# A new order of calls on all engines of a four-layer graph network kernel

**Trace summary.** One profiled execution on the slowest core, in us unless ns is written; L12 is line 12 of the kernel. 1 busy time (PEld: TensorE's weight loads), 2 busy tenths in 40 slices (PEclk: granted clock), 3 DMA queues, 4 the chain that ended last, 5 costly groups with the idle time before them and its releaser, 6 DMA issues.

```text
span 224.8 us, 6525 instructions; the slowest of 8 cores (223.7 to 224.8 us)
## 1 busy us (share of the span) xinstructions
PE 213.4 (95%) x2335; PEld 181.6 (81%) x2335; DVE 185.3 (82%) x501; ACT 191.1 (85%) x724; POOL 145.8 (65%) x162
## 2 busy tenths in 40 slices
PE   6897999999999999999999999999999999989991
PEld 2595988987897999898988899799988889868740
DVE  1452697887999598879989989999999999889995
ACT  4579999999999999799989999899969889977211
POOL 3037773665678368759478648957674757869742
PEclk9999999999999999999999999999999999999998
DMA  6991521010101010010100100010000000010112
GB/s 128 311 284 63 100 89 51 0 46 5 50 1 47 3 49 3 3 47 3 50 0 4 48 3 0 3 47 4 0 4 37 13 0 3 1 51 0 50 48 93
DMA packets 5072, 9.80 MB, mean 44 GB/s; under 512 B 560, under 2 KB 944, under 8 KB 5040
## 3 DMA queue, kind: packets, MB, share of 16 engines
q1 hardware_dynamic: 5040, 9.38, 14.4%
HBM read 7.28 MB, written 2.10 MB: 42 GB/s over the span
## 4 chain that ended last, share of the span: by engine, by line
PE 59%; ACT 15%; POOL 8%; DVE 7%; issue 5%; DMA 3%; SPq 1%; POOLq 0%; DVEq 0%
PE ring L380 13%; PE ring L433 10%; ACT probs L794 9%; PE ring L458 9%; PE scores L423 7%; PE ring L396 6%; PE ring L446 5%; POOL probs L1426 4%; PE scores L409 3%; PE ring L520 3%; DMA adj<-in_adj 3%; ACT pT L808 3%; PE ring L361 1%; DVE neg_max L1058 1%; PE scores L483 1%
## 5 line engine op out<-in xcount | busy, mean ns | idle before, releaser
L1426 POOL TENSOR_TENSOR probs<-probs,inv_denom 128x512 f32<-128x512 f32 x64 | 65.7, 1045 | 50.0 <-DVE inv_denom L1064 49.8
L794 ACT ACTIVATE probs<-scores,neg_max 128x128 f32<-128x128 f32 x256 | 94.9, 444 | 1.6 <-DVE neg_max L1058 1.6
L794 ACT ACTIVATION_READ_ACCUMULATOR probs<-scores,neg_max 128x1 f32 x256 | 72.1, 282 | 0.0
L1058 DVE TENSOR_REDUCE neg_max<-scores 128x4 f32<-128x512 f32 x64 | 40.7, 683 | 8.1 <-PE scores L423 7.9
L808 ACT COPY pT<-ring 128x512 f32<-128x512 f32 x64 | 37.2, 648 | 8.6 <-PE ring L433 8.6
L433 PE MATMUL ring<-ident,probs 128*128 128x128 f32 x256 | 35.2, 277 | 1.7 <-POOL probs L1426 1.6
L433 PEld LDWEIGHTS ring<-ident,probs 128*128 128x128 f32 x256 | 28.2, 140 | 6.3 <-issue 2.5
L423 PEld LDWEIGHTS scores<-kT,qT 32*128 32x128 f32 x512 | 16.7, 186 | 4.9 <-issue 4.7
L423 PE MATMUL scores<-kT,qT 32*128 32x128 f32 x512 | 19.8, 284 | 0.2 <-ACT kT L779 0.2
L446 PE MATMUL ring<-pT,v 128*32 128x128 f32 x512 | 19.3, 279 | 0.2 <-ACT pT L808 0.2
L446 PEld LDWEIGHTS ring<-pT,v 128*32 128x32 f32 x512 | 11.9, 109 | 5.9 <-ACT pT L808 2.4
(11 more groups left out here) (157 smaller groups left out, 581.9 us busy)
## 6 DMA issues: line engine op xcount, KB each, us to landing
x_turned<-in_x_turned SPq DMA_DIRECT2D x8, 256.0 KB, 3.6
x_in_A<-in_x SPq DMA_DIRECT2D x8, 256.0 KB, 3.2
out<-result SPq DMA_DIRECT2D x7, 256.0 KB, 2.0
stage_A<-in_w_A SPq DMA_DIRECT2D x4, 256.0 KB, 5.7
stage_B<-in_w_B SPq DMA_DIRECT2D x2, 512.0 KB, 9.2
later_rows<-in_later_rows SPq DMA_DIRECT2D x1, 388.0 KB, 10.8
first_rows<-in_first_rows SPq DMA_DIRECT2D x1, 256.0 KB, 7.5
stage_conv<-in_w_conv SPq DMA_DIRECT2D x1, 256.0 KB, 10.8
```

Of the source, the lines that this page charges most:

```text
L794: last = nc.scalar.activation(probs[s][:, b, h, :], scores[g][:, slot * P:(slot + 1) * P], ACT.Exp, bias=neg_max[s][:, g, slot:slot + 1], ...
L1058: nc.vector.tensor_reduce(neg_max[u % 2][:, g, :], scores[g][:].rearrange("p (n k) -> p n k", k=P), AX_X, ALU.max, negate=True).then_inc(m ...
L1426: tt(probs_, probs_, by, ALU.mult).then_inc(probs_ready[b * FC + c], 1)
```

**Old kernel.**

| quantity | value |
|---|---|
| time, median of 3 runs | 226.72 us (226.68 to 227.96) |
| span of the profiled execution, slowest core | 224.8 us (cores 223.7 to 224.8) |
| TensorE matmul busy | 213.4 us, 95% |
| VectorE busy | 185.3 us, 82% |
| ScalarE busy | 191.1 us, 85% |
| GpSimd busy | 145.8 us, 65% |
| matmul busy in 20 us windows, from 20 to 200 us | 19.75, 19.51, 20.00, 20.00, 20.00, 19.94, 20.00, 19.77, 19.43 |
| VectorE busy in the same windows | 14.88, 16.25, 16.86, 17.33, 18.25, 18.63, 18.34, 18.50, 18.36 |
| granted TensorE clock, mean by core | 0.992 to 0.998 |
| longest wait in total | GpSimd's `probs` for VectorE's `inv_denom`, 49.8 us in 27 waits |

**Computes.**

```python
x = layernorm(x + L0(x))    # attention, 8 heads of 32, mask adj == 0 -> -inf, w_proj, then o + LN(o)*gamma + beta
x = layernorm(x + L1(x))    # attention, 8 heads, biases on q, k, v and the output, mask (1 - adj) * -1e9
x = layernorm(x + L2(x))    # (D^-1/2 adj D^-1/2) @ (x @ weight) + bias
x = layernorm(x + L3(x))    # A = adj @ x, C = adj @ x + b; max over n of relu(A[:, :, None, n] + (C - A)[:, :, n, None])
```

**Modification.** No instruction is added, removed or altered. The lists of calls of TensorE, ScalarE, VectorE and GpSimd get another order in prologue, body and epilogue; SyncE's list stays. In the body some calls also move to another step: the output product of an A unit from `u - 1` to `u - 2`, `mix` from `u - 2` to `u - 3`, `convolve` from `u - 3` to `u - 4`, the final norm from `u - 6` to `u - 7`, while the statistics of the last layer go from `u - 5` to `u - 4` and the next unit's `save_q` and all exponentials of an A unit move one step earlier. The core of the diff (TensorE's body and epilogue, and parts of VectorE's and GpSimd's):

```diff
...
             def step(u):
+                if is_unit(u - 3, "B"): mix(u - 3)
+                if is_unit(u - 2, "A"): output(u - 2)
+                if is_unit(u - 2, "B"): probs_transpose(u - 2, 2)
+                if is_unit(u - 5, "B"): pool_product(u - 5)
+                if is_unit(u - 4, "B"): convolve(u - 4)
+                if is_unit(u, "A"): project(u, 1, "k")
                 if is_unit(u, "B"): project(u, 0, "q")
-                if is_unit(u, "A"): project(u, 1, "k")
+                if is_unit(u - 2, "B"): values(u - 2)
                 if is_unit(u, "B"): project(u, 1, "k")
-                if is_unit(u - 5, "B"): pool_product(u - 5)
...
-                if is_unit(u - 2, "B"): mix(u - 2)
-                if is_unit(u, "A"): project_v(u)
                 if is_unit(u + 1, "A"): project(u + 1, 0, "q")
-                if is_unit(u - 3, "B"): convolve(u - 3)
-                if is_unit(u - 1, "A"): output(u - 1)
-                if is_unit(u - 1, "B"): values(u - 1)
...
             values(last_unit - 1)
+            pool_product(last_unit - 4)
             mix(last_unit - 2)
             output(last_unit - 1)
+            project_v(last_unit)
+            probs_transpose(last_unit, 1)
             convolve(last_unit - 2)
-            probs_transpose(last_unit, 1)
             keep_warm(1)
             probs_transpose(last_unit, 0)
-            pool_product(last_unit - 4)
+            mix(last_unit - 1)
+            values(last_unit)
+            convolve(last_unit - 1)
+            probs_transpose(last_unit, 2)
+            output(last_unit)
+            probs_transpose(last_unit, 3)
             keep_warm(1)
...
```

VectorE's epilogue:

```diff
...
             normalise_c(last_unit - 1)
+            pool_terms(last_unit - 2)
             normalise_b(last_unit)
             statistics("B", last_unit, 1)
-            pool_terms(last_unit - 2)
+            pool_centre(last_unit - 2)
             statistics("D", last_unit - 1)
             normalise_b(last_unit, 1)
...
```

GpSimd's epilogue:

```diff
...
             inverse_root("B", last_unit - 1)
             scale_probs(last_unit, 1, 0)
-            scale_probs(last_unit, 1, 1)
             inverse_root("C", last_unit - 2)
             inverse_root("D", last_unit - 4)
             residual_c(last_unit - 1)
+            scale_probs(last_unit, 1, 1)
             save_pool_lo(last_unit - 2)
...
```

More of the change, by code:

```diff
@@ L574, in _ @@
             values(0)
+            project(2, 1, "k")
+            output(0)
             project(2, 0, "q")
-            output(0)
             project_v(1)
-            project(2, 1, "k")
-            fold_bias()
+            probs_transpose(1, 1)
+            probs_transpose(1, 0)
             score_mask(2)
-            probs_transpose(1, 1)
             score(2, 0)
@@ L632, in _ @@
             project(last_unit - 1, 0, "q")
+            mix(last_unit - 4)
+            output(last_unit - 3)
             project(last_unit - 1, 1, "k")
+            probs_transpose(last_unit - 2, 0)
+            probs_transpose(last_unit - 2, 1)
             convolve(last_unit - 4)
             score_mask(last_unit - 1)
-            probs_transpose(last_unit - 2, 0)
             score(last_unit - 1, 0)
+            score(last_unit - 1, 2)
             score(last_unit - 1, 1)
-            score(last_unit - 1, 2)
             score(last_unit - 1, 3)
+            probs_transpose(last_unit - 2, 3)
+            project_v(last_unit - 1)
             probs_transpose(last_unit - 2, 2)
-            probs_transpose(last_unit - 2, 1)
-            probs_transpose(last_unit - 2, 3)
+            transpose_input(last_unit)
             values(last_unit - 2)
             pool_product(9)
-            transpose_input(last_unit)
-            project_v(last_unit - 1)
+            project(last_unit, 1, "k")
             output(last_unit - 2)
             project(last_unit, 0, "q")
-            project(last_unit, 1, "k")
+            probs_transpose(last_unit - 1, 1)
             score_mask(last_unit)
-            probs_transpose(last_unit - 1, 1)
             probs_transpose(last_unit - 1, 0)
@@ L853, in _ @@
             save_k(0)
+            split_weights(3, 4)
             input_hi(1)
-            split_weights(3, 4)
+            exps(0, 0, 2)
             exps(0, 0, 0)
+            exps(0, 0, 1)
             exps(0, 0, 3)
-            exps(0, 0, 1)
-            exps(0, 0, 2)
+            exps(0, 1, 0)
+            exps(0, 1, 1)
             exps(0, 1, 3)
-            exps(0, 1, 1)
             exps(0, 1, 2)
-            exps(0, 1, 0)
+            save_q(1)
             save_k(1)
-            save_q(1)
@@ L866, in _ @@
             seed_scores(1, 3)
             save_v(0)
+            save_probs(0, 1)
+            input_hi(2)
             save_probs(0, 0)
-            input_hi(2)
-            save_probs(0, 1)
             save_probs(0, 2)
             save_probs(0, 3)
+            exps(1, 0, 2)
+            heads_hi(0)
+            exps(1, 0, 1)
             exps(1, 0, 0)
-            heads_hi(0)
-            exps(1, 0, 2)
-            exps(1, 0, 1)
             exps(1, 0, 3)
+            exps(1, 1, 3)
+            exps(1, 1, 2)
@@ L878, in _ @@
+            save_k(2)
+            exps(1, 1, 1)
             exps(1, 1, 0)
             save_q(2)
+            seed_scores(2, 3)
+            save_probs(1, 1)
             save_columns()
+            save_probs(1, 0)
+            save_v(1)
             split_weights(BLOCKS_A, BLOCKS_A + 1)
[L882 to L888, removed]
+            exps(2, 0, 3)
@@ L926, in step @@
+                if is_unit(u, "B"): exps(u, 0, 0)
+                if is_unit(u - 1, "B"): save_probs(u - 1, 2)
+                if is_unit(u, "A"): save_v(u)
                 if is_unit(u, "A"): exps(u, 0, 2)
-                if is_unit(u - 1, "B"): save_probs(u - 1, 2)
-                if is_unit(u, "B"): save_v(u)
+                if is_unit(u, "A"): exps(u, 0, 1)
+                if is_unit(u - 1, "A"): heads_hi(u - 1)
+                if is_unit(u, "B"): exps(u, 0, 2)
+                if is_unit(u, "B"): exps(u, 0, 3)
@@ L947, in _ @@
+                if is_unit(u + 1, "A"): save_q(u + 1)
+                if is_unit(u, "B"): exps(u, 1, 2)
+                if is_unit(u - 1, "B"): heads_hi(u - 1)
+                if is_unit(u, "B"): exps(u, 1, 0)
+                if is_unit(u, "A"): exps(u, 1, 2)
+                if is_unit(u, "A"): exps(u, 1, 1)
+                if is_unit(u, "A"): exps(u, 1, 3)
             for u in steps:
                 step(u)
+            exps(last_unit - 2, 1, 3)
             exps(last_unit - 2, 1, 1)
-            exps(last_unit - 2, 1, 0)
@@ L952, in _ @@
-            exps(last_unit - 2, 1, 2)
-            exps(last_unit - 2, 1, 3)
-            save_q(last_unit - 1)
+            save_k(last_unit - 1)
             seed_scores(last_unit - 1, 3)
-            save_k(last_unit - 1)
+            save_probs(last_unit - 2, 1)
             save_probs(last_unit - 2, 0)
+            save_probs(last_unit - 2, 3)
+            exps(last_unit - 1, 0, 3)
+            save_v(last_unit - 1)
             save_probs(last_unit - 2, 2)
-            save_probs(last_unit - 2, 1)
@@ L960, in _ @@
-            save_probs(last_unit - 2, 3)
+            input_hi(last_unit)
+            exps(last_unit - 1, 0, 0)
+            heads_hi(last_unit - 2)
+            exps(last_unit - 1, 0, 1)
             exps(last_unit - 1, 0, 2)
-            heads_hi(last_unit - 2)
-            exps(last_unit - 1, 0, 0)
+            exps(last_unit - 1, 1, 3)
             exps(last_unit - 1, 1, 2)
-            input_hi(last_unit)
-            exps(last_unit - 1, 0, 3)
-            exps(last_unit - 1, 0, 1)
-            exps(last_unit - 1, 1, 3)
+            exps(last_unit - 1, 1, 0)
@@ L1218, in _ @@
             split_weights(1, 2)
+            make_masks()
             split_weights(2, 3)
-            make_masks()
+            row_max(0, 2)
             row_max(0, 0)
+            row_max(0, 1)
             row_max(0, 3)
-            row_max(0, 1)
-            row_max(0, 2)
-            split_weights(3, 4)
             invert(0, 0)
             invert(0, 1)
+            row_max(1, 2)
             row_max(1, 1)
+            row_max(1, 3)
             row_max(1, 0)
-            row_max(1, 3)
-            row_max(1, 2)
+            split_weights(3, 4)
             heads_lo(0)
@@ L1238, in _ @@
             statistics("A", 0)
+            row_max(2, 3)
+            row_max(2, 0)
+            split_weights(BLOCKS_A, BLOCKS_A + 1)
+            normalise_a(0)
+            scale_graph()
             save_folded()
-            row_max(2, 0)
+            row_max(2, 1)
+            heads_lo(1)
+            input_lo(3)
             row_max(2, 2)
-            scale_graph()
-            normalise_a(0)
-            heads_lo(1)
-            row_max(2, 1)
-            split_weights(BLOCKS_A, BLOCKS_A + 1)
@@ L1247, in _ @@
-            input_lo(3)
-            row_max(2, 3)
             split_weights(BLOCKS_A + 1, BLOCKS_A + 2)
```

(92 more changed lines are left out.)

209 lines of the change are left out of this document (90 added, 119 removed).

**Estimate beforehand.** The prediction took TensorE to set the pace from 20 to 200 us, with VectorE busier in the tail. Its terms summed as 226.7 - 0.5 - 0.5 - 0.7 + 0.8 = 225.8 us, range 223.4 to 228.6.

**Effect.** Change in run time: -0.44%.

The kernel after takes 225.30 us against 226.57 us for the kernel before (medians of 20 runs each on one chip). The ratio of the two is 0.9956, with a 95% interval of 0.9941 to 0.9971: faster by 0.44%, or 1.0 us, clear of noise and small.

What follows compares the result with a forecast made beforehand.

Steps and rivals of the forecast that it cites:

- The middle of the kernel: From 20 to 200 us, where TensorE sets the pace: reordering gives back at most about 1.6 us, counted as 0.5.
- VectorE's instructions get shorter: Better spacing against GpSimd could free 3.4 us over 16 normalisations, but buys nothing in the stretch where TensorE is full.
- The same effect: In the tail, where VectorE is busier than TensorE: shorter VectorE instructions gain 0.5 us, few of the 16 lying there.
- Moving a reduction of 0.69 us off the last graph's chain: In the tail: the reduction into pool_max leaves the stretch after the last graph's second statistics, gaining up to 0.7 us.
- The late last scaling: In the tail: last scaling of probabilities, behind two inverse roots and a residual, costs up to 1.5 us, counted as 0.8.
- The strongest risk: In the epilogue: output, mixing and convolution done a step later start the last pair's chain 3 us later, giving 229.5 us.

**Why the total came out right and its terms did not.**

The forecast was 225.8 us, 0.9 us less than before; measured was 0.44% less, 1.0 us, at 225.30 us in the median. The time lay in the range. The terms, one by one:

- **The middle of the kernel can give back at most the 1.6 us of TensorE's visible gaps, and 0.5 us was counted: near in size, by luck.** From the second unit's to the last unit's score products it took 169.81 us instead of 170.48, 0.67 less. But the gaps did not close. From 21 to 191 us TensorE was idle for 0.98 us, against 1.02 before, so that most of the 0.67 us came out of time in which it is recorded as busy, and the visible gaps are no bound for that. Which calls carry it was not isolated: 0.32 us lie in the first three steps, 0.26 in one step in the middle.
- **VectorE's instructions get shorter, and where TensorE is full that buys nothing: right.** VectorE's busy time fell by 4.3 us. Over five steps in the middle (fifth to tenth unit) it was busy for 49.8 us instead of 53.1 in the mean of the cores, and the stretch took 60.24 us instead of 60.27. What remains open is one step, from the tenth unit to the eleventh, which got 0.26 us shorter and has a held-up instruction in the kernel before.
- **The same effect was counted with 0.5 us in the tail: wrong.** The instructions that had been held up in the kernel before lie between 64 and 172 us (slowest core). In the tail none of its normalisations of a pair of graphs had started within a long GpSimd instruction, and they took the same 0.73 or 0.74 us per pair in both kernels. The term is 0 there.
- **Moving a reduction of 0.69 us off the last graph's chain gives 0.7 us: right in kind, too large.** Put back, it cost 0.53 us in its stretch and gave back 0.15 in the one before: 0.38. Two small instructions, 0.35 us together, had taken part of its place.
- **The late last scaling costs 0.8 us: wrong, with the sign reversed.** Its transposes did begin later, 14.98 instead of 13.53 us after the last score product, about the 1.5 us that was forecast. But with the scaling alone put back to its early place the kernel after was 0.83 us slower up to the last second-layer statistics. The step that failed was to take VectorE's queue as something that merely hides half of the delay. VectorE's queue was the chain: the inverse root behind the scaling is what VectorE's next normalisation waits for (0.79 us with the scaling first), and what VectorE does behind it moves with it.
- **The strongest risk, a deeper pipeline that leaves more work behind and costs 3 us: did not come.** From the last score product to the last second-layer statistics it took 19.39 us, 0.11 more than before.
- **What was left out: the order of the very last calls.** From the last third-layer statistics to the last result it takes 4.71 instead of 5.35 us, since VectorE reduces and measures the first graph while GpSimd makes the second graph's inverse root. Behind the last result 0.18 us of this are given back (2.48 instead of 2.30 us).

The errors cancel by chance. The four effects that were sized (0.67 us in the body, 0.38 for the reduction, 0.83 for the scaling, 0.64 for the last calls) add up to 2.52 us, and the stretches up to the last result together gave 1.55. The effects are not independent: the three in the tail make 1.85 us, where the tail's new order behind the new body is worth 1.44 in all, and of the body's 0.67 us only 0.08 are left at the last result when the tails keep their old order. The last 0.18 us go behind the last result, which leaves 1.37. The time itself fell by 1.0 us by the ratio and by 1.27 by the medians; the stretch ahead of the marks, which is not in these sums, varied between 20.96 and 21.63 us over the ten profiles.

**The main cause of the measured gain is the order of the calls in the tail.** With all four engines' tails in their old order behind the new body, everything from the second unit's scores to the last result took 200.81 us, where the kernel before took 200.89 and the kernel after 199.34. So 1.47 of the 1.55 us hang on the order of the tails. From the last second-layer statistics on the kernel takes 10.14 us instead of 11.13, and 11.12 with the old tails. The body alone gains 0.67 us at its own end, but with the old tails these are lost in the next 19 us, for a reason that stays open; the new tails behind the old body were not measured, so that it is not shown that they would give the whole gain without the new body. That the new order spares VectorE its waits on GpSimd is true, but over the middle of the body it bought nothing. In the tail such waits would cost: two kernels in which VectorE's last calls alone had been exchanged met one of some 1.0 us there, and neither the kernel before nor the one after has it.

**What to carry to other kernels.**

Price a shorter instruction by where it stands: here 3.3 us less of VectorE's time over five steps in which TensorE is recorded as full bought 0.03 us, while in the tail a scaling of 1.04 us ahead of an inverse root cost 0.83. In the tail, look first for the short instruction that the busiest engine waits for, and for what stands ahead of it in its own queue. A residual of 1.28 us moved ahead of an inverse root in the body made the kernel's body 2.4 us longer. Do not read a bound on the gain from the visible gaps of an engine whose busy time contains overlap. A filler tests an engine's slack only by as much as its busy time grows, here by 1.1 us for 4.2 us of fillers. Lists of calls of several engines are made for one another: the new order of VectorE's last calls in the old surroundings made the kernel 1% slower, the same order with the others made it 0.4% faster.

**What the runs showed of the hardware.**

An instruction of VectorE that starts while GpSimd runs a long one is recorded as busy for as long as it is held up. The timeline of before has such a pair:

```profile
88.04 1.28 POOL L1395 TENSOR_TENSOR resid_B<-x_in_B,later_rows 128x512 f32<-128x512 f32 x1
...
88.61 1.19 DVE L1116 TENSOR_SCALAR x_in_B<-z_A,mean_var_A,rstd_A 128x256 f32<-128x256 f32 x2
```

and that of after the same two normalisations beside a short instruction:

```profile
89.10 0.74 DVE L1119 TENSOR_SCALAR x_in_B<-z_A,mean_var_A,rstd_A 128x256 f32<-128x256 f32 x2
89.22 0.84 POOL L1443 TENSOR_TENSOR rstd_C<-var_eps_C,minus_half 128x2 f32<-128x2 f32 x1 [0.63 <-DVE var_eps_C L1110]
```

So part of VectorE's 185.3 busy us was waiting. It holds for normalisations with one tensor from SBUF and for instructions with two, even short ones (two of one element per partition took 1.36 us instead of 0.35 beside a subtraction of 1.27 us). It does not show for a normalisation that reads PSUM: in the kernel after, one into x_in_C starts at 212.56 us, within a subtraction that runs from 211.81 to 213.08, and takes 0.53 us, as its like do elsewhere (0.53 and 0.54). The Trainium skill, "SBUF — State Buffer", section "Who interferes with whom", says that VectorE and GpSimd share one pair of ports that the first to start holds for its whole instruction, against `tensor_scalar` in its two-port modes and against instructions with two SBUF inputs. The trace agrees for the long instructions of GpSimd. It does not show it for the inverse roots on two elements: rstd_C is recorded with 0.84 us, and the normalisation that starts within it takes no longer than any other. The Trainium skill, "Perfetto Trace Analysis", section "GPSIMD Engine Instruction", calls the recorded span of a GpSimd instruction unreliable, which fits this.
